# Shorter clears between tile 1's gathers, and fewer constant matmuls, in an embedding tower on eight cores

**Trace summary.** How to read it: one execution, slowest core, us unless ns; L and a number is a source line. 1 busy time by engine, 2 the same in 40 slices (tenths; PEclk the granted TensorE clock), 3 DMA queues, 4 the chain that set the end, 5 groups by cost and what they waited for, 6 DMA issues and landing times.

```text
span 55.2 us, 963 instructions; the slowest of 8 cores (54.1 to 55.2 us)
## 1 busy us (share of the span) xinstructions
PE 48.6 (88%) x350; PEld 39.4 (71%) x350; DVE 36.6 (66%) x86; ACT 16.3 (30%) x43; POOL 38.1 (69%) x54
## 2 busy tenths in 40 slices
PE   4999999989999995999799999999996297959960
PEld 2327799969996442989699999999971296529910
DVE  1049878899959999899999999431244469935100
ACT  0903970699970220011001010281041001015040
POOL 4019888888988888988889888998887773000000
PEclk9999999999999999999999999999999999999999
DMA  0288989998720000000000011000100000000000
GB/s 0 41 95 239 238 291 279 320 312 244 229 6 6 6 6 4 8 6 6 6 1 5 6 18 6 0 6 6 6 6 6 6 6 6 0 0 0 12 0 0
DMA packets 3100, 3.36 MB, mean 61 GB/s; under 512 B 851, under 2 KB 2200, under 8 KB 3096
## 3 DMA queue, kind: packets, MB, share of 16 engines
q1 hardware_dynamic: 2244, 3.07, 20.6%
q0 software_dynamic: 832, 0.21, 4.8%
q10 hardware_dynamic: 20, 0.02, 0.1%
HBM read 3.30 MB, written 0.00 MB: 60 GB/s over the span
## 4 chain that ended last, share of the span: by engine, by line
POOL 64%; DMA 10%; issue 9%; PE 7%; POOLq 3%; DVE 2%; ACT 2%
POOL emb L269 44%; POOL spacer L281 19%; DMA cols_i<-in_ids_cols 5%; DMA emb<-in_tbl,cols_i 4%; PE wide L487 3%; POOLq L116 3%; PE wide L481 2%; DVE prod L325 1%; DVE summed L333 1%; PE turned L494 1%; ACT h L633 1%; PE turned L472 1%; ACT feat L591 0%; ACT y L636 0%
## 5 line engine op out<-in xcount | busy, mean ns | idle before, releaser
L269 POOL DMA_INDIRECT emb<-in_tbl,cols_i x26 | 26.8, 1031 | 7.2 <-issue 4.5
L325 DVE TENSOR_TENSOR prod<-emb 128x192 f32<-128x192 f32 (+25 forms) x52 | 22.7, 473 | 7.9 <-DMA emb<-in_tbl,cols_i 6.5
L472 PE MATMUL turned<-consts_sb,prod 128*128 128x128 f32 (+1 forms) x80 | 10.1, 280 | 2.3 <-DVE prod L325 2.3
L472 PEld LDWEIGHTS turned<-consts_sb,prod 128*128 128x128 f32 (+1 forms) x80 | 9.3, 191 | 3.6 <-DVE prod L325 2.3
L281 POOL MEMSET spacer<- 128x448 f32 x22 | 10.8, 490 | 0.0
L425 PE MATMUL wide<-tbl_sb,onehot 128*128 128x128 f32 (+1 forms) x76 | 10.4, 286 | 0.3 <-ACT emb L584 0.3
L425 PEld LDWEIGHTS wide<-tbl_sb,onehot 128*128 128x128 f32 x76 | 9.7, 191 | 0.5 <-issue 0.4
L481 PE MATMUL wide<-feat,w_sb 128*128 128x128 f32 x64 | 8.5, 278 | 0.7 <-ACT feat L591 0.4
L481 PEld LDWEIGHTS wide<-feat,w_sb 128*128 128x128 f32 x64 | 7.7, 192 | 1.1 <-ACT feat L591 0.5
L316 DVE COPY_PREDICATED wide<-bits,wide 128x128 f32<-128x128 int32 (+7 forms) x17 | 7.2, 451 | 1.3 <-issue 1.1
L591 ACT COPY feat<-turned 128x128 f32<-128x128 f32 (+1 forms) x6 | 1.6, 265 | 18.1 <-PE turned L472 13.9
(11 more groups left out here) (36 smaller groups left out, 22.7 us busy)
## 6 DMA issues: line engine op xcount, KB each, us to landing
w_sb<-in_w SPq DMA_DIRECT2D x1, 1024.0 KB
tbl_sb<-in_small_tbl SPq DMA_DIRECT2D x2, 256.0 KB
w_sb<-in_w SPq DMA_DIRECT2D x1, 512.0 KB
tbl_sb<-in_small_tbl SPq DMA_DIRECT2D x1, 480.0 KB
emb<-in_tbl,cols_i POOLq DMA_INDIRECT x26, 2.4
tbl_sb<-in_small_tbl SPq DMA_DIRECT2D x1, 192.0 KB
tbl_sb<-in_small_tbl SPq DMA_DIRECT2D x1, 160.0 KB
consts_sb<-in_consts SPq DMA_DIRECT2D x1, 64.0 KB
```

What stands on the lines that cost most here:

```text
L269: nc.gpsimd.indirect_dma_start(out=emb[:, t, LARGE_PLACE[f] * D:(LARGE_PLACE[f] + 1) * D], out_offset=None, in_=tables[f], in_offset=bass. ...
L325: return nc.vector.tensor_tensor(prod[:, t0:t1, r:r + m, :], a, b, ALU.mult)
L472: last = nc.tensor.matmul(into[0:rows, 0:P], src[:, d, :] if terms > 1 else summed[:, :], ident, is_transpose=True, start=(d == 0), stop=( ...
```

**Starting point.**

| What | us |
|---|---|
| median of 3 runs | 57.62 |
| the profiled execution's own time | 57.81 |
| its span on the slowest core | 55.2 |
| GpSimd's share of the chain that ended last | 64% |
| VectorE's products: idle time ended by a gather that landed | 6.5 |
| GpSimd: 26 gathers, busy | 26.8 |
| GpSimd: 22 clears, busy | 10.8 |
| granted TensorE clock, mean of this core | 1.000 |

**Task.**

```python
e = jnp.stack([tbl_0[ids[:, 0]], ..., tbl_31[ids[:, 31]]], axis=1)   # (2048, 32, 16), float32
row, col = pairs i < j of the 32 fields                              # 496 pairs
z = jnp.sum(e[:, row, :] * e[:, col, :], axis=2)                     # (2048, 496)
h = jnp.concatenate([z, dense_ctx], axis=1)                          # (2048, 512)
h = jnp.maximum(h @ W_top1 + b_top1, 0.0)                            # 512 -> 512
h = jnp.maximum(h @ W_top2 + b_top2, 0.0)                            # 512 -> 256
y = h @ W_top3                                                       # 256 -> 1
```

**Modification.** The clears behind tile 1's gathers (i from 13 on) write 352 elements per partition where they wrote 448; those of tile 0 stay. Ahead of the turn of tile 1's blocks 2 and 3, one and two constant matmuls are issued where there were three and five.

```diff
 SPACER = 448
+SPACER_LATER = 352
 LAST_CLOSE = 4
...
-WARM_TURN = {(1, 2): 3, (1, 3): 5}
+WARM_TURN = {(1, 2): 1, (1, 3): 2}
...
                 if i < T * L - LAST_CLOSE:
-                    nc.gpsimd.memset(spacer[:, i * SPACER:(i + 1) * SPACER], 0.0)
+                    nc.gpsimd.memset(spacer[:, i * SPACER:i * SPACER + (SPACER if i < L else SPACER_LATER)], 0.0)
```

**Estimate beforehand.** GpSimd's alternating gathers and clears were taken to bound the kernel. Nine shorter clears save 0.85 us and the cut constant matmuls nothing, so 57.62 - 0.85 = 56.8 us, range 56.4 to 57.5.

**Effect.** Run time went down by 1.1%.

The changed kernel takes 57.29 us (median of 6 runs) where the kernel before took 57.70 us beside it. The ratio is 0.9887 with a 95% interval of 0.9837 to 0.9936, so the gain is 57.70 x 0.0113 = 0.65 us, between 0.37 and 0.94 us. In two of the six runs core 3 had a span of 58.7 and 58.9 us; the ratio leaves such runs out, and with all six counted the mean is 58.4 us against 57.6 us for the kernel before.

A forecast was written before the change was run, and what follows sets the result against it.

The forecast's parts named there:

- one term: Tile 1's nine shortened clears: each saves 0.084 to 0.105 us, together 0.76 to 0.94 us, say 0.85 us.
- the step on the constant matmuls: Ahead of tile 1's later turns: the six removed constants lie in waits, so no gain and probably no loss.
- the forecast's mark of 1%: Whole kernel: faster by over 1% had chance 0.72, within 1% 0.19, slower by over 1% 0.09.
- GpSimd's chain of gathers and clears sets the end: GpSimd from 3.93 us: unbroken alternation of gathers and clears bounds the kernel until the last gather starts at 44.94 us.
- the low end of the forecast: Tile 1's clears: 0.084 us saved each if the 0.49 to 0.10 us difference is all slope; nine give 0.76 us.
- What follows each gather should move with it; nothing new ends last.: Behind the gathers: later work shifts along; TensorE's 1.62 us idle before tile 1's third block is twice the shift.
- The strongest way to the other side: Final layers at half clock after thinner stretch, layer 2 costing 1.90 us more: about 58.7 us; slower by over 1%: 0.09.
- Gathers that stretch at a closer pitch: GpSimd gathers, milder rival: closer pitch lengthens them, eating a third to all of the gain; no separate chance given.

**Why the prediction was right, and where it was not.**

The forecast was 56.8 us, a gain of 0.85 us; the ratio of 0.9887 makes it 0.65 us (0.37 to 0.94). The main cause is the nine shorter clears, which took 0.73 us off the chain of gathers and clears that sets the end. On cores 0 to 3 that gain came only together with the cut of the constants: the slowest of them had a mean span of 55.31 us before, 55.26 us with the clears alone cut, and 54.46 us with both. The direction and the chain were right, one term was too large, and the step on the constant matmuls was wrong, on cores 0 to 3 above all. That the time still came out so near is in part luck: the forecast's sum holds the cut of the constants for nothing, so it gives 56.8 us for the clears alone too, and these gained about 0.25 us, not told from none. The gain is 1.13%, and its interval (0.64% to 1.63%) has the forecast's mark of 1% inside it, so whether it passes that mark isn't settled.

- **What bounds the kernel.** "GpSimd's chain of gathers and clears sets the end" was right for the profiled execution. The chain that ended last is the same one after the change. Its last gather starts at 43.98 instead of 44.94 us, and the profiled span fell from 55.2 to 54.4 us.
- **The main cause and its size.** The nine clears behind tile 1's gathers went from 0.49 to 0.41 us: 22 clears take 10.1 instead of 10.8 us, which is 0.73 us off that chain. The forecast had 0.084 to 0.105 us for each, 0.85 us in all; they measured 0.081. The mis-sized term is the slope. Clears of 448, 352 and 160 elements took 0.49, 0.41 and 0.25 us, a slope of 0.83 ns per element on a fixed 0.12 us, and the low end of the forecast had taken the 0.10 us of a one-element clear for the fixed part. On cores 4 to 7 the shorter clears alone, with all the constants in place, took the mean span of the slowest of these cores from 55.26 to 54.46 us, so there this step was right as it stood.
- **"The constant matmuls lie in waits; no gain from cutting them, probably no loss."** This step failed in both directions. The waits were read on core 0 alone. On cores 0 to 3 the clears alone gained nothing, and cutting the constants too gained 0.80 us of span. There ScalarE takes some of TensorE's results late, and TensorE comes to the constants late as well, so that they end behind the data that the turn waits for. Core 3 of the kernel before shows it already: the copy of block 2 came 0.8 us late, and the five constants held the last turn until 0.50 us behind VectorE's last sum (0.05 to 0.06 us on the other seven cores). In the changed kernel, with two constants there, a copy 1.0 us late cost nothing: the turn came 0.05 us behind the sum. In the other direction, with the constants cut and the clears as before, the kernel took 1.0046 of the time before: TensorE's wait ahead of block 2's turn was 2.14 us on a core, where 1.62 us had been read, its granted clock then fell to half, and the turn and layer 1 took 1.4 us longer. So the constants aren't a free filler in either direction.
- **"What follows each gather should move with it; nothing new ends last."** Wrong on cores 0 to 3. There ScalarE starts late on results that TensorE has finished: by a microsecond on the copy of block 2, and in one profile of the clears alone by 4.5 us on layer 2's output, which gave that core a span of 59.2 us. In the kernel before, with gathers at least 1.60 us apart up to the last four, no core showed it for layer 2's output (one showed 0.8 us on the copy of block 2, beside the closer last gathers), and with the constants alone cut none did either. With clears of 352 elements the gathers came down to 1.52 us apart, and in five profiles of such kernels 14 of the 20 cores numbered 0 to 3 were 0.4 us or more late on layer 2's output. With clears of 160 elements all four had late starts (one of them on layer 1's outputs in place of layer 2's), and the kernel took 61.56 us. The constants that were left have to fit behind such a late copy; in the changed kernel two of them ended 0.10 us ahead of the turn that they precede.
- **The strongest way to the other side.** A clock that falls was named, with 58.7 us. It did not fall in the profile of the changed kernel, but in two of that kernel's six runs core 3 had a mean granted clock of 0.971 and a span of 58.7 and 58.9 us; no trace shows where in those runs. In the traces that show a fall the place was another than the forecast's: with the constants alone cut the half clock met block 2's turn and layer 1, and layer 2's 1.90 us was at full clock again; with the clears alone cut it followed 3.75 us in which TensorE waited for ScalarE's late output.
- **Gathers that stretch at a closer pitch.** In the changed kernel this took nothing that can be seen (26.8 us of gathers before, 26.7 us after). With clears of 160 elements it took 0.5 to 1.2 of 1.4 us on the four cores that had no late starts.

What stays open is why ScalarE starts late, and why on cores 0 to 3 only. The rows show that it comes with a closer pitch of GpSimd's gathers (or with the shorter clears, which changed together with the pitch), that the data were finished, and that putting clears behind the last gathers too doesn't end it. No run tried to name a path that is shared, nor whether the recording of the profile has a part in it.

By the Trainium skill (TensorE: Matmul & The Clock Gate, Part 1) the clock has two levels, half and full, by how busy TensorE has been; the trace agrees: with the constants alone cut, a core had 0.25 us of matmuls from 42 to 44 us, and its granted clock was 0.85 from 44 to 46 us and 0.50 from 46 to 48 us.

**What to carry to other kernels.**

Filler that stands in a wait is tied to that wait's length: when an edit shortens the wait, cut the filler with it, and when the wait stays, leave the filler. Size it by the core that has the least room for it, not by the one whose profile is at hand. Test the halves of such an edit one by one, since here 0.9957 and 1.0046 alone made 0.9873 together. And when a spacer on one engine is shortened, look at the starts of the other engines on all cores, not at the chain of the slowest one alone: its own saving may be exact, and the loss turn up elsewhere, here on cores 0 to 3 alone.

**What the runs showed of the hardware that was not expected.**

- ScalarE's late starts came only on cores 0 to 3, and beside gathers closer than 1.60 us; the longest was 4.5 us. On cores 4 to 7 layer 2's output started 0.03 to 0.04 us behind its last matmul in all eight profiles. The kernel before has one too, off the path: on core 3 block 2's turn ended at 45.24 us and was copied at 46.02 us, behind the last gathers, which have no clears between them.
- A gather's own time depends on what falls on it. The last three gathers, without clears between them, took 1.12, 1.15 and 1.08 us on a core of the changed kernel, and 0.95 us each once clears of 0.41 us stood between them and VectorE's multiplies fell almost wholly outside the gathers. The clears under the multiplies kept their 0.41 us. The Trainium skill (GPSIMD Engine Reference, Specifications) says that GpSimd shares its interfaces to SBUF with VectorE and contends with instructions of two SBUF inputs, as these multiplies are; the gathers' two sets of rows agree with it.
